# Order of TensorE's three jobs in the expert loop: transpose, up product, down product

**Profiler page.** One profiled execution on the slowest core, in us unless ns is written; L12 is line 12 of the kernel. 1 busy time (PEld: TensorE's weight loads), 2 busy tenths in 40 slices (PEclk: granted clock), 3 DMA queues, 4 the chain that ended last, 5 costly groups with the idle time before them and its releaser, 6 DMA issues.

```text
span 354.4 us, 7200 instructions
## 1 busy us (share of the span) xinstructions
PE 308.3 (87%) x2137; PEld 259.0 (73%) x2137; DVE 241.7 (68%) x649; ACT 220.1 (62%) x395; POOL 161.5 (46%) x177
## 2 busy tenths in 40 slices
PE   6999999799989899893042999999999999999991
PEld 4434797596779666551042999999999999999991
DVE  6767846657951137897981577777777777777771
ACT  2799929756975478653032577787776656565650
POOL 3240049460000003551215777777777777654552
PEclk9999999999999999999555799999999999999997
DMA  7880295000000391000051222223356366500000
GB/s 240 254 316 8 70 338 181 2 0 3 1 2 2 87 337 51 0 1 3 1 251 31 55 72 72 70 72 74 76 170 191 111 167 201 155 31 27 27 27 6
DMA packets 21086, 33.53 MB, mean 95 GB/s; under 512 B 5094, under 2 KB 14987, under 8 KB 20410
## 3 DMA queue, kind: packets, MB, share of 16 engines
q1 hardware_dynamic: 16282, 23.99, 21.7%
q0 software_dynamic: 4256, 9.08, 8.6%
q10 hardware_dynamic: 512, 0.00, 0.1%
HBM read 19.14 MB, written 14.99 MB: 96 GB/s over the span
## 4 chain that ended last, share of the span: by engine, by line
PE 71%; DVE 12%; issue 4%; ACT 4%; SPq 3%; DMA 3%; POOL 1%; POOLq 0%; DVEq 0%; ACTq 0%
PE bank L800 20%; PE bank L791 20%; DVE Z L1136 5%; PE bank L616 4%; DMA Z<-in_z 2%; PE bank L784 2%; PE bank L594 2%; PE bank L586 2%; PE bank L696 2%; PE bank L695 2%; PE bank L559 2%; PE bank L717 2%; PE bank L724 2%; PE bank L735 2%; PE bank L313 1%
## 5 line engine op out<-in xcount | busy, mean ns | idle before, releaser
L800 PE MATMUL bank<-Z,p2T 128*128 x608 | 84.6, 283 | 0.7 <-ACT p2T L965 0.5
L791 PE MATMUL bank<-xgT,p2T 128*128 128x128 f32 x608 | 82.8, 281 | 1.7 <-ACT p2T L971 1.4
L965 ACT ACTIVATE p2T<-p2T 128x512 f32<-128x512 f32 x76 | 47.9, 630 | 50.6 <-DVE p2T L1343 50.5
L791 PEld LDWEIGHTS bank<-xgT,p2T 128*128 128x128 f32 x608 | 75.6, 196 | 2.5 <-DVE xgT L1337 2.4
L800 PEld LDWEIGHTS bank<-Z,p2T 128*128 128x128 f32 x608 | 74.2, 192 | 3.7 <-issue 1.1
L1343 DVE TENSOR_TENSOR p2T<-bank,b1T 128x512 f32<-128x512 f32 x76 | 51.7, 681 | 0.5 <-issue 0.3
L971 ACT ACTIVATE p2T<-Z 128x512 f32 x76 | 46.6, 614 | 0.0
L1337 DVE COPY xgT<-bank 128x128 f32<-128x128 f32 x76 | 22.2, 292 | 25.8 <-PE bank L784 25.4
L250 POOL TENSOR_TENSOR XR<-XR,ZA 128x512 f32<-128x512 f32 x6 | 9.2, 1532 | 65.9 <-DVE ZA L245 65.9
L519 POOL DMA_INDIRECT ZA<-xrows,idx x31 | 30.1, 973 | 18.7 <-DVE idx L1329 9.6
L533 POOL DMA_INDIRECT out<-ZA x29 | 28.5, 981 | 21.6 <-DVE ZA L1358 18.1
(11 more groups left out here) (248 smaller groups left out, 534.2 us busy)
## 6 DMA issues: line engine op xcount, KB each, us to landing
brows<-blank SPq DMA_DIRECT2D x1, 5016.0 KB
Z<-in_z SPq DMA_DIRECT2D x4, 1024.0 KB, 9.0
ZA<-brows SPq DMA_DIRECT2D x29, 132.0 KB
xrows<-XR SPq DMA_DIRECT2D x1, 2176.0 KB, 6.5
Z<-in_w SPq DMA_DIRECT2D x1, 2048.0 KB, 9.2
ZB<-brows SPq DMA_DIRECT2D x9, 132.0 KB
b2s<-in_b SPq DMA_DIRECT2D x1, 512.0 KB, 9.0
ZA<-xrows,idx POOLq DMA_INDIRECT x31, 2.6
```

The costliest lines, as they stand in the source:

```text
L791: mm = pe.matmul(bank[2 + n % 2][:, k * P:(k + 1) * P], w1t[:, n % 2, k * P:(k + 1) * P], xgT[:, n % 2, :], start=True, stop=True)
L800: mm = pe.matmul(bank[6 + n % 2][:, 0:P], hg[:, n % 2, k * P:(k + 1) * P], w2s[:, bass.ds(e * F + k * P, P)], start=(k == 0), stop=(k == K ...
L965: act.activation(hg[:, n % 2, :], hs[:, n % 2, :], ACT.Gelu).then_inc(s["fge"], 1)
```

**Timings so far.**

- Time, median of 3: 355.71 us (355.63 to 356.74)
- The profiled execution, its own time: 356.18 us
- Its span in the profile: 354.4 us
- TensorE matmul (PE) busy, whole span: 308.3 us (87%)
- VectorE (DVE) busy: 241.7 us (68%)
- ScalarE (ACT) busy: 220.1 us (62%)
- GpSimd (POOL) busy: 161.5 us (46%)
- From 280 to 300 us: PE, DVE, ACT busy: 20.00, 15.78, 11.50 us of 20
- Granted TensorE clock from 200 to 340 us: 1.00 of full speed

**Task.**

```python
def _L0_ffn_ref(x, W_g, w1, b1, w2, b2):
    B, S, H, E, K = (8, 512, 128, 8, 2)
    logits = jnp.einsum('bsh,he->bse', jax.lax.stop_gradient(x), W_g)
    probs = jax.nn.softmax(logits, axis=-1)
    top_w, top_idx = jax.lax.top_k(probs, K)
    h = jnp.einsum('bsh,ehf->bsef', x, w1) + b1
    h = jax.nn.gelu(h, approximate=False)
    expert_out = jnp.einsum('bsef,efh->bseh', h, w2) + b2
    sel = jnp.take_along_axis(expert_out, top_idx[..., None], axis=2)
    out = jnp.einsum('bskh,bsk->bsh', sel, top_w)
    return out
...
x = x + _L0_conv_ref(_ln_c(x), ...)
t = _to_tokens(x)
t = t + _L0_ffn_ref(_ln_t(t), L0_ffn_W_g, L0_ffn_w1, L0_ffn_b1, L0_ffn_w2, L0_ffn_b2)
```

**Modification.** The list of stages that TensorE is given has its first two entries exchanged. In a pass t TensorE ran `up` of tile t+1, then `x_turn` of tile t+2, then `down` of tile t; now it runs `x_turn` of tile t+2, then `up` of tile t+1, then `down` of tile t. Nothing else differs: the lists of ScalarE and VectorE, all waits and all buffers stay as they are.

```diff
-            tiles(pe, expert_of, (up, 1), (x_turn, 2), (down, 0))
+            tiles(pe, expert_of, (x_turn, 2), (up, 1), (down, 0))
```

**Outcome.** Run time went down by 0.93%.

The changed kernel takes 352.6 us (median of 5 runs, 351.97 to 353.45) where the kernel before takes 355.71 us (5 runs, 355.12 to 356.74). The ratio is 0.9907, 95% interval 0.9882 to 0.9932: about 0.9% faster. The profiled execution took 352.22 us, its span is 350.4 us; before, they were 356.18 and 354.4 us.

What follows compares the result with a forecast made beforehand. It took the loop of up product, bias add, Gelu and down product, 3.89 us for two tiles, as the bound. Gaining 38 x 0.10 = 3.8 us, less some for filling, gave 352.0 us; eight times in ten 351.0 to 354.7 us.

Steps and rivals of the forecast that it cites:

- A hidden wait for Gelu behind a busy TensorE: In the tile loop, Gelu's end probably releases the down product's weight load; 0.11 us hidden in every second down product.
- The size of the loop's gain: Up product to the up product two tiles on: about 0.10 us less for two tiles, 38 x 0.10 = 3.8 us.
- The filling: Filling of the pipeline: gives back some of the 3.8 us gain; no size given.
- The strongest case for slower: Bias add starts no earlier, VectorE late: 0.11 us more per loop, 4.2 us, 359.9 us; slower by over 0.3% 0.07.

**Why the prediction was right, and where its parts were off.**

- **The main cause.** The kernel was held up by a loop of dependences that the busy time hides: up product, bias add on VectorE, Gelu on ScalarE, down product of the same tile, and right behind that the up product two tiles on. The bias add was held behind VectorE's copy of a transpose that TensorE ran only after the up product. With the transpose first, the add starts 1.20 us after its up product begins, before 1.41 us. From the sixth to the last Gelu that made 2.27 us of the 3.1 us between the two median times. Two runs show that this is the cause. With TensorE's old order kept and only the transpose taken from one tile further ahead, so that the copy need not wait, the kernel took 351.5 us (ratio 0.9851, 0.9806 to 0.9897; median of the kernel before beside it 356.2 us), and 3.1 us less from the sixth to the last Gelu. And with the old kernel's add delayed by 0.14 us by an extra copy on VectorE, every two tiles took 0.141 us longer, the whole delay.
- **A hidden wait for Gelu behind a busy TensorE** was the prediction's first step, read from a down product that took 1.00 us in every second tile and a weight load that followed Gelu's end by 0.14 us. It held: over tiles 7 to 71 that delay is 0.15 us in 60 of 65 tiles; delaying the add by 0.14 us turned the 1.00 us into 1.14 us, and taking the transpose from a tile further ahead made it mostly 0.89 us. In the changed kernel the delay is still 0.15 us in 52 of the 65 tiles, with the transpose from further ahead in only 13: after the change the loop still sets the pace, but only just. The Trainium skill, "TensorE: Matmul & The Clock Gate" (section "Architectural detail: the array is 16× 32×32, not 1× 128×128"), says that TensorE can pull weight loads ahead of matmuls in flight. The traces agree: in undisturbed products, whose input is ready early, the load starts 0.11 us before its matmul (272.83 and 272.94 us in the changed kernel), while in the delayed ones of the old kernel with the later add both start at 226.11 us.
- **The size of the loop's gain was overestimated.** The prediction let the add start up to 0.31 us earlier, charged 0.11 us for the transpose that now lies between a down product and the up product two tiles on, and came to 3.69 to 3.79 us for two tiles and 38 x 0.10 = 3.8 us. The add came 1.41 - 1.20 = 0.21 us earlier, so 0.21 - 0.11 = 0.10 us was left of the loop, at the lower end of the forecast: two undisturbed tiles went from 3.90 us to about 3.81 us, just above TensorE's own 3.78 us. The step that was mis-sized is the gain for two tiles: put at 0.10 us for all 38 pairs, it came to 0.09 us in undisturbed tiles and, by the 2.27 us over 70 tiles, to 0.065 us on average. One reason is that from about the 22nd tile on every fourth tile of the changed kernel still takes up to 0.17 us more than its neighbours; by the means, two tiles lie 0.05 us above the undisturbed 3.81 us, before only 0.02 us above 3.90 us. The loop reads four tiles' expert numbers into registers at that rate, which may be the reason; it wasn't tried.
- **The filling was forecast with the wrong sign.** It was to give some of the gain back; in the two traces it took 18.93 us instead of 20.28 us. With the transpose first, the second tile's transpose no longer stands in TensorE's order behind the first up product while that waits for its weights. With the new order in the first passes alone, the kernel took 354.75 us (ratio 0.9956, 0.9931 to 0.998), and its filling 18.99 us, while the repeating part stayed at 137.1 us. Not all of the 1.35 us is the order's: in both traces with the short filling TensorE's clock fell and rose about 3 us earlier than before, and it fell before the loop began. At the same mean granted clock of 0.949, three runs with the new order in the first passes alone took 354.28 to 354.72 us and four of the kernel before 355.00 to 355.50 us, which puts the order's part at about 0.8 us, from few runs.
- **The total** was near (352.0 us forecast, 352.6 us measured) because two errors of opposite sign nearly cancelled, which is luck: 1.5 us too much from the loop, and about 0.8 us (3.1 us less the loop's 2.3 us) of gain outside the loop, where a loss was forecast.
- **The strongest case for slower** was that the add starts no earlier since VectorE comes late from the tile before. In most tiles it did not happen: in 50 of tiles 7 to 71 the add began 1.20 to 1.21 us after its up product. But the margin is small: in a tile without delay VectorE finished that work and the copy at 272.84 + 0.28 = 273.12 us, and the up product, begun at 272.05 us, releases VectorE about 1.09 us later, at 273.14 us (the delay seen when an extra copy was put ahead of the add in the changed kernel). In 14 of the 65 tiles that copy did start late, 0.89 to 1.15 us after the up product's start instead of 0.80 us, and the add began at 1.23 to 1.35 us; why VectorE was late there stays open.

**What to carry to other kernels.**

An engine that shows no idle time can still wait inside a loop of dependences; look for a period that alternates, and for a start that always follows another engine's end by the same delay. Add up the loop from one use of the engine to the next one that depends on it, and divide by the tiles it spans: that, not the busy time, says what shortening a step is worth. In an in-order queue, put the short job whose result unblocks a shared engine ahead of the long one, but count its own time where it now lies on the loop; taking it from a tile further ahead avoids that price. Before a gain in a stretch of slow clock is put down to a change, look where the granted clock fell and rose in both traces: here it differed by 3 us already ahead of the changed code.

**What the hardware showed beyond that.**

TensorE's clock rose 3 us earlier in the trace of the changed kernel, but no run shows that the new order did it. From 193 to 196 us both kernels run at a granted clock of 0.50 (1.2 GHz), and eight records of a product take about twice as long as later (2.05 against 1.06 us). Before, TensorE stood idle at 196.47 to 196.85 us, waiting for the copy, and the clock reached full speed (2.4 GHz) within the slice from 199 us; the columns are stretch, length, busy time and count of PE, PEld, DVE, ACT and POOL, then the granted clock and DMA:

```profile
196.00:197.00 1.00, 0.62 (x4) 0.22 (x2) 0.49 (x2) 0.00 (x0) 0.70 (x2) 0.50 0.10 26
...
199.00:200.00 1.00, 1.00 (x8) 1.00 (x8) 0.82 (x2) 0.00 (x0) 0.75 (x1) 0.69 0.29 70
```

Changed, it rose in the slice from 196 us, 3 us earlier:

```profile
196.00:197.00 1.00, 1.00 (x8) 1.00 (x8) 0.88 (x2) 0.15 (x1) 0.69 (x2) 0.70 0.27 57
```

But it had also fallen 3 us earlier, in a part of the kernel that the change does not touch and while TensorE had no work (from 164.1 to 171.5 us in both traces). Before, it fell in the slice from 168 us:

```profile
168.00:169.00 1.00, 0.00 (x0) 0.00 (x0) 0.93 (x3) 0.00 (x0) 0.00 (x0) 0.95 0.00 0
```

and changed, in the slice from 165 us:

```profile
165.00:166.00 1.00, 0.00 (x0) 0.00 (x0) 0.90 (x4) 0.01 (x1) 0.91 (x2) 0.94 0.03 8
```

The Trainium skill, "TensorE: Matmul & The Clock Gate" (section "What's actually happening"), says that the slow clock is the default and that activity releases it. The traces agree as far as this: the clock fell while TensorE was idle (0.00 busy in both slices above) and rose while it was busy (1.00 in the slices from 199 and 196 us).

Fewer gaps did not always bring an earlier rise. With the transpose taken from a tile further ahead, TensorE was busy without a gap from 194 us, and its clock rose only in the slice from 198 us (0.69). In the changed kernel with the add made later it was as busy, and the clock rose in the slice from 199 us (0.75); the filling, with the extra copies in it, then took 19.93 us, against the changed kernel's 18.93 us. In the kernel before with the add made later TensorE was idle for a third of the slice from 195 us, and the clock rose in the slice from 197 us (0.94).

The mean granted clock also differs from run to run of one kernel: in the 17 runs of the kernel before, four at 0.949 took 355.00 to 355.50 us and six at 0.941 to 0.942 took 357.54 to 358.37 us. None of the 12 runs with the new order in the first passes alone was below 0.943. Whether the new order shortens the slow stretch on average was not separated from this variation.
